# Batch 0 ahead in the attention: the query exponentials on ScalarE, the numerators on PE, the mask on VectorE, and four returned tiles taken in one step

### What is the reference?

```python
phi_q = jax.nn.elu(q) + 1.0
phi_k = jax.nn.elu(k) + 1.0
kv = jnp.einsum('bshd,bshe->bhde', phi_k, v)
z = jnp.sum(phi_k, axis=1)
num = jnp.einsum('bshd,bhde->bshe', phi_q, kv)
den = jnp.einsum('bshd,bhd->bsh', phi_q, z)[..., None] + 1e-06
out = (num / den).reshape(B, S, D)
...
x = x + 0.5 * _L0_ffn_ref(_layernorm(x, axis=-1), ...)
x = x + _L0_attn_ref(_layernorm(x, axis=-1), ...)
x = x + 0.5 * _L0_ffn_ref(_layernorm(x, axis=-1), ...)
```

### What was edited?

In DVE's list the sum and the statistics of tiles 4 and 5 move from behind expert tile 21 to behind expert tile 22, the last one, in one step with tiles 6 and 7. ACT takes batch 0's query exponentials ahead of batch 1's normalisation. PE does batch 0's numerators ahead of batch 1's transposes. DVE does batch 0's query sum and its masks ahead of `begin(2)`, the sum and statistics of group 2. All other batches keep their order.

```diff
-BACK = {16: (0, 1), 17: (2, 3), 21: (4, 5), 22: (6, 7)}
+BACK = {16: (0, 1), 17: (2, 3), 22: (4, 5, 6, 7)}
...
             take_kv(0)
+            take_q(0)
             normal1(1)
-            take_q(0)
...
                 sum_kv(b)
+                if b == 0:
+                    numerators(0)
                 if more:
                     turn1(b + 1)
-                numerators(b)
+                if b >= 1:
+                    numerators(b)
...
             begin(1)
             phi_k(0)
+            phi_q(0)
+            mask_kv(0)
             begin(2)
-            phi_q(0)
             for b in range(B):
-                mask_kv(b)
+                if b >= 1:
+                    mask_kv(b)
```

### What does the profiler show before the change?

How to read it: one execution, slowest core, us unless ns; L and a number is a source line. 1 busy time by engine, 2 the same in 40 slices (tenths; PEclk the granted TensorE clock), 3 DMA queues, 4 the chain that set the end, 5 groups by cost and what they waited for, 6 DMA issues and landing times.

```text
span 244.5 us, 4534 instructions
## 1 busy us (share of the span) xinstructions
PE 196.4 (80%) x1403; PEld 165.0 (68%) x1403; DVE 126.4 (52%) x511; ACT 116.8 (48%) x329; POOL 121.3 (50%) x186
## 2 busy tenths in 40 slices
PE   5988397999936966786997699998885799999940
PEld 2943286999926956565774367778533799999930
DVE  3879101222103424658567868996541477766630
ACT  2670014665503651894977767432000766666620
POOL 6652774441471474867522263176771054454450
PEclk9999767999995995897999999999999999999996
DMA  6999682997652021119995000010117377775400
GB/s 168 318 338 300 240 290 88 292 303 266 233 114 47 24 64 43 25 66 407 428 410 228 0 0 3 1 47 26 47 47 261 129 262 244 253 254 178 142 1 0
DMA packets 29752, 40.26 MB, mean 165 GB/s; under 512 B 4229, under 2 KB 20392, under 8 KB 28704
## 3 DMA queue, kind: packets, MB, share of 16 engines
q1 hardware_dynamic: 20368, 32.07, 36.8%
q0 software_dynamic: 2496, 4.76, 7.6%
q10 hardware_dynamic: 6864, 3.14, 4.5%
HBM read 10.78 MB, written 14.46 MB: 103 GB/s over the span
## 4 chain that ended last, share of the span: by engine, by line
PE 51%; DVE 10%; POOL 10%; issue 9%; ACT 7%; DMA 6%; ACTq 3%; another core or an unknown queue 1%; POOLq 1%; DVEq 0%
PE bank L927 18%; PE bank L915 17%; POOL row_scratch L571 3%; DMA xn_scratch<-xn 3%; PE bank L1036 3%; ACT xn L665 2%; ACTq L324 2%; PE bank L908 2%; PE bank L783 2%; DVE ysb L1434 2%; PE bank L1046 2%; DMA Xg<-xn_scratch,srcu 1%; POOL rstd L477 1%; POOL xnT L556 1%; POOL pay L463 1%
## 5 line engine op out<-in xcount | busy, mean ns | idle before, releaser
L655 ACT ACTIVATE hT<-bank,ewc_own 128x128 f32<-128x128 f32 x184 | 52.4, 368 | 72.6 <-issue 32.0
L927 PE MATMUL bank<-ew,hT 128*128 x368 | 51.5, 286 | 8.7 <-issue 7.6
L915 PE MATMUL bank<-xT,ewc_own 128*128 128x128 f32 x368 | 52.0, 287 | 3.2 <-issue 1.4
L927 PEld LDWEIGHTS bank<-ew,hT 128*128 128x128 f32 x368 | 47.1, 201 | 9.7 <-issue 9.7
L915 PEld LDWEIGHTS bank<-xT,ewc_own 128*128 128x128 f32 x368 | 47.7, 202 | 4.4 <-issue 2.9
L579 POOL DMA_INDIRECT out_dram<-ysb,eqrq x23 | 22.5, 979 | 30.9 <-DVE ysb L1287 16.8
L533 POOL DMA_INDIRECT Xg<-xn_scratch,srcu x23 | 22.0, 957 | 17.6 <-PE bank L908 6.8
L1263 DVE TENSOR_TENSOR ysb<-bank,ewc_own 128x128 f32<-128x128 f32 x23 | 6.7, 291 | 46.4 <-PE bank L927 28.7
L783 PE MATMUL bank<-ones_bf 128*128 128x512 bf16 x72 | 19.7, 404 | 4.7 <-POOL ident L428 2.6
L556 POOL DMA_INDIRECT xnT<-slot_scratch,posu x16 | 15.6, 974 | 11.5 <-DMA slot_scratch<-ysb 7.3
L571 POOL DMA_INDIRECT row_scratch<-pay,posu x16 | 15.8, 988 | 10.9 <-DVE posu L1228 6.9
(11 more groups left out here) (215 smaller groups left out, 315.5 us busy)
## 6 DMA issues: line engine op xcount, KB each, us to landing
ewc_own<-ew SPq DMA_DIRECT2D x46, 322.0 KB
row_scratch<-xn SPq DMA_DIRECT2D x8, 1024.0 KB, 10.5
ew<-in_L_ffn_W_dram SPq DMA_DIRECT2D x1, 2048.0 KB, 11.2
ew<-in_L_ffn_W_dram SPq DMA_DIRECT2D x8, 256.0 KB
slot_scratch<-ysb ACTq DMA_DIRECT2D x23, 64.0 KB, 1.5
eqrq<-row_scratch SPq DMA_DIRECT2D x15, 70.0 KB
x<-in_L_attn_x_dram SPq DMA_DIRECT2D x4, 256.0 KB, 4.7
xn_scratch<-xn ACTq DMA_DIRECT2D x4, 256.0 KB, 7.0
```

The costliest lines, as they stand in the source:

```text
L655: last = A(hT[:, t.slot, c * P:(c + 1) * P], bank[2 + t.parity][:, c * P:(c + 1) * P], ACT.Relu, bias=ewc[t.ahead][:, B1_AT + c:B1_AT + c ...
L915: last = mm(bank[2 + t.parity][:, c * P:(c + 1) * P], ewc[t.ahead][:, c * P:(c + 1) * P], xT[:, t.slot, :], start=True, stop=True)
L927: last = mm(bank[4 + t.parity][:, 0:D], hT[:, t.slot, c * P:(c + 1) * P], ew[:, bass.ds(e[k], 1), W2_AT + c * D:W2_AT + (c + 1) * D].squee ...
```

### What were the times without the change?

| what | before |
|---|---|
| median of three runs, us | 244.84 |
| lowest of three runs, us | 244.45 |
| the profiled execution: its own time, us | 246.3 |
| the profiled execution: span, us | 244.5 |
| PE busy, us (share of the span) | 196.4 (80%) |
| DVE busy, us (share) | 126.4 (52%) |
| ACT busy, us (share) | 116.8 (48%) |
| POOL busy, us (share) | 121.3 (50%) |
| mean granted TensorE clock, share of full speed | 0.934 |

### Did it help?

Run time went up by 1.2%.

The changed kernel is slower, by 1.2%. Its median is 248.54 us (245.12 to 250.81, 26 executions), that of before 246.73 us (241.86 to 327.35, 26 executions). The ratio to before is 1.0123, with a 95% interval of 1.0081 to 1.0165. (It compares only those executions that lie within 1.5% of the fastest one of their kernel, so it isn't the quotient of the medians, and with few executions one very fast one moves it.) Taken over all executions but the one of 327 us, the means differ by 2.0 us, with 1.1 to 3.0 us as the 95% interval from resampling the executions.

What follows compares the result with a forecast made beforehand. The prediction took POOL's chain from group 1's statistics to the last gather to bound the stretch up to batch 1. Its likeliest case saved about 0.9 us, all passing to the end: 243.9 us, range 241.8 to 248.2 us.

Steps and rivals of the forecast that it cites:

- what bounds the stretch: Up to batch 1: POOL, not PE, sets the end; group 2's statistics ended 0.5 us before POOL used them.
- the step that turned the sign: Last expert output on DVE: without tiles 4 and 5 ahead, it would start near 91.05 us instead of 93.62 us.
- the forecast that POOL would start between 1.0 us earlier and 0.8 us later: POOL's step for group 2, after begin(2), which was to end between 100.0 and 101.8 us.
- the strongest on the other side: Last expert output still at 93.6 us, DVE idles for the queries, POOL's step 3.3 us later: 248.2 us.
- the gain that didn't come: Likeliest case: about 0.9 us saved where the change acts, all of it passing to the end, 243.9 us.
- the gain from the four tiles in one step: Group 1's statistics on DVE: four tiles take about 2.4 us, ending near 93.8 us, 1.6 us earlier.
- the numerators of batch 0 are off the chain: On PE: doing batch 0's numerators earlier lies outside the chain of waits; no size given.

### Why was the prediction wrong?

The prediction was 243.9 us, a gain of 0.9 us, with a range up to 248.2 us. The kernel took 248.54 us, slower by 1.2%.

**The main cause.** Distances here are counted from the start of the last expert output, the step in which DVE takes the product of the last of the 23 expert tiles. On DVE, the sum and statistics of group 2 were moved behind batch 0's query sum and masks, and these wait for the queries and ScalarE's exponentials of them. DVE stood idle for 2.56 and 2.37 us in front of the query sum in two traces of the changed kernel, and the statistics of group 2 ended 9.56 and 10.25 us behind the last expert output instead of 6.87 us. POOL, which needs them to go on to the last gathers, waited 1.1 and 2.0 us, and batch 1's numerators came 1.5 and 2.2 us later. With that order alone, in the kernel before, the time rose from 247.45 to 249.76 us, a ratio of 1.0135 (1.0069 to 1.0201). With it alone undone in the changed kernel, the median was 246.70 us, against 249.55 us for the changed kernel and 246.76 us for before in the same run.

**Right: what bounds the stretch.** The prediction said that POOL's chain of normaliser and gathers sets the end of the stretch up to batch 1, and that the statistics of group 2 had only 0.5 us to spare ahead of POOL's step. Both hold: every kernel whose statistics of group 2 came within 6.9 us of the last output has batch 1's numerators at 19.2 to 19.7 us, every one with 9.6 us or more has them at 20.7 to 21.9 us. Not all of POOL's delay reached the numerators, though: POOL's step started 2.3 us later in the first trace of the changed kernel, the numerators 1.5 us. Behind that step one POOL instruction of the normaliser took 0.19 us instead of 0.62 us, and the last gather landed 2.41 us behind its issue instead of 2.75 us.

**Wrong: the step that turned the sign.** The prediction took it that the last expert output was held back by the sum and statistics of tiles 4 and 5 ahead of it, and that without them it would start 2.57 us earlier, "directly behind" the one before. It did not. With nothing between the two outputs, the second started 2.16 and 2.86 us behind the first in the two traces of the changed kernel, 1.49 us in the changed kernel with DVE's order put back, and 2.87 us in the kernel before with only the four tiles in one step; with the two tiles between them it was 2.86 us. So without the two tiles it came 0.7 and 1.4 us sooner in two of four traces and no sooner in the other two; "directly behind" would have been 0.3 us, which none shows. The trace of before had said that the two tiles don't hold it: DVE was done with them and then stood idle for 1.53 us in front of that output. The output waits for one thing, PE's signal behind the second of the two products that PE does for an expert tile, and that product waits for nothing that DVE does between the two outputs: it needs ScalarE's part of its own tile and that DVE has taken tile 20's output. All the earlier times of keys, queries and masks hung on that step, and the forecast that POOL would start between 1.0 us earlier and 0.8 us later hung on them. It started 2.3 and 3.0 us later, counted from the last output. This was the case that the prediction named as the strongest on the other side: POOL's step 3.3 us later, and 248.2 us. That the measured 248.54 us lies so near is in part luck. The prediction counted from 244.84 us, the median of three executions of before, and over 26 executions that median is 246.73 us. So the loss is 1.8 us by the medians and 2.0 us by the means, not 3.3 us. Of the 4.6 us between the forecast and the measured time, 1.9 us is this shift of the base, 0.9 us the gain that didn't come and 1.8 us the loss.

The Trainium skill, Perfetto Trace Analysis, Summary: the profiler window per engine type, says that the reported end of a TensorE instruction is an estimate. The trace agrees that the shown ends don't tell when the outputs can be taken: the last 16 expert matmuls of the changed kernel are shown over 90.25 to 92.20 us, while the outputs taken from them start at 93.33 and 95.49 us. What held PE's signal back was not found.

**Wrong by the same step: the gain from the four tiles in one step.** Its length was sized rightly: 2.4 us forecast from the end of the last output to the statistics of group 1, and 2.37 us measured. But it was booked as a gain of 1.6 us for these statistics, all of which came from the output that was to be earlier. Without that they ended 2.66 us behind the start of the last output instead of 1.75 us, and with that step alone the sum of group 3 started 0.48 us later. It isn't shown to be a part of the changed kernel's loss: with tiles 4 and 5 alone put back there, the numerators of batch 1 came at 21.66 us, for 20.66 and 21.40 us with the step. There POOL's step for group 2 waits for DVE anyway.

**Right: the numerators of batch 0 are off the chain.** ScalarE's and PE's new order alone left the statistics of group 2, POOL's step, the sum of group 3 and batch 1's numerators within 0.2 us of where they were, counted from the last output. It took 245.85 us for 247.45 us, a difference that the executions don't secure (-1.3 us by the means, -2.9 to 0.4).

**Where the difference of the two traces lies.** The span of the changed kernel's first trace is 3.8 us longer than that of before. Of this, 2.5 us lie ahead of the output of tile 20 (the third from the end), where both run the same instructions; -0.7 us is the last output, which came closer behind tile 20; 1.5 us is the attention up to batch 1's numerators; -0.1 us lies from there to batch 0's last look-up; 1.7 us is the look-up stretch described below; and -1.1 us is the rest of the program. Only the third is shown to come from the change. The last is no gain of it: the rest takes 94.9 us in the trace of before and 93.7 to 94.3 us in all seven others, including those of kernels with only one part of the change.

### What carries over to other kernels?

Where an engine works through its list in order, moving a step ahead of another puts the moved step's inputs in front of the other too: ask when those inputs come, and who waits for the step that is overtaken. A sum that fills the wait for another engine is free; behind the wait it is late by all of it. And before a late step is booked as "held back by what stands ahead of it", look for idle time between that work and the step: if the engine stood idle there, the step waited for another engine, and taking the work away need not bring it forward.

### What did the runs show of the hardware?

TensorE's clock was lower in the look-up stretch in some traces only, and in the eight traces this went together with the time at which the stretch was reached. The stretch runs from ScalarE's last look-up activation of batch 0 (the GELU of the feed-forward) to the last part of batch 0's statistics behind the feed-forward. The rows below give, for this stretch: its start and end and its length in us, PE busy (instructions), granted clock, DMA share, GB/s. The kernel before:

```profile
140.31:149.61 9.30, 8.52 (x52) 1.00 0.01 2
```
The kernel before with ScalarE's and PE's order:

```profile
142.07:151.37 9.30, 8.53 (x52) 1.00 0.01 2
```
The changed kernel, first trace:

```profile
143.58:154.55 10.97, 10.20 (x52) 0.84 0.01 1
```
The kernel before with four tiles in one step:

```profile
144.87:155.83 10.96, 10.19 (x52) 0.84 0.01 1
```
The same 52 instructions take 9.30 us at the full 2.4 GHz, and 1.66 us more where part of them runs at 1.2 GHz. In both cases PE had been idle for 2.3 us just before the first product in it (2.33 us before, 2.32 us in the changed kernel). All four traces that reached the stretch by 142.5 us kept the full clock; all four that reached it from 143.6 us on did not, and one of these is a kernel without DVE's new order, as one with it alone is among the first four. Four against four shows that it goes together with the time, not why. If it holds, a kernel delayed past that point pays 1.7 us more than its delay, so the change may cost more in the time than in the attention; this was not tried apart. The Trainium skill, TensorE: Matmul & The Clock Gate, Part 1: The HAM clock gate, says that the gate's monitor runs freely and doesn't start with the kernel, so the same kernel can meet it differently from run to run. No run here shows that for this stretch: both traces of the changed kernel had the lower clock in it.

The last expert output started between 1.49 and 3.58 us behind the one before it in the eight traces: 2.86 to 3.58 us in the four with tiles 4 and 5 between them, 1.49 to 2.87 us in the four with nothing between. Counted from tile 20's output it came 7.3 to 7.4 us later in six of the eight, and 6.6 and 6.0 us later in two of those with nothing between. So a small gain from moving the two tiles is neither shown nor ruled out. What PE does there is open.
